# Reordering the query squares, the last tile's weights and the last tile's score turn in an eight-core decoder kernel

## What was changed

Three orders are changed; no work is added except that one run of products which nothing reads is taken away.

- The first of the second half's query squares on ScalarE comes ahead of the first tile's exponentials, where before both the first and the second came behind eight of them.
- On VectorE, the weights of the last tile (tile 3) are scaled one step earlier each: the first half of its heads ahead of the square roots of tiles 0 and 1, the second half ahead of their statistics and of the taking of tile 2's output.
- On TensorE, the last tile's turn and scores come ahead of both halves of the `compress_w1` rows, and the `keep_going` of two products between them is gone. On ScalarE, the copy of the first half's turned rows comes behind the last tile's copy and exponentials.

```diff
@@ cross1_act
                 table_for(act, do, ACT.Exp)
+                queries_act(act, do, 1, (0,))
                 a1.exp(act, do, 0, 0)
-                queries_act(act, do, 1, (0, 1))
+                queries_act(act, do, 1, (1,))
                 a1.exp(act, do, 0, 1)
@@ cross1_dve
                 a1.maxima(dve, do, 3, 1)
+                a1.normalise(dve, do, 3, 0)
                 roots5(dve, do, (0, 1), ())
                 cross1_out(dve, do, (0, 1))
-                a1.normalise(dve, do, 3, 0)
+                a1.normalise(dve, do, 3, 1)
                 x5_stats(dve, do, (0, 1))
                 a1.take(dve, do, 2)
-                a1.normalise(dve, do, 3, 1)
                 last_norms_dve(dve, do)
@@ spline_pe
                 score_pe(pe, 2)
-                spline_in_pe(pe, 0)
-                keep_going(pe, 6, 2)
                 score_turn_pe(pe, 3)
                 score_pe(pe, 3)
+                spline_in_pe(pe, 0)
                 spline_in_pe(pe, 1)
@@ spline_act
                     exp_act(act, do, b)
-                x5_T.act(act, do, 0)
                 score_act(act, do, 3)
                 exp_act(act, do, 2)
                 exp_act(act, do, 3)
+                x5_T.act(act, do, 0)
                 x5_T.act(act, do, 1)
```

## The program it belongs to

```python
def _L1_xattn_ref(x, context, ...):          # 16 heads of 64, 77 context rows and one null row
    xn = layer_norm(x, g_norm)
    q = xn @ Wq
    k, v = jnp.split(ctx @ Wkv, 2, axis=-1)
    ...
    q = l2norm(q) * q_scale
    k = l2norm(k) * k_scale
    sim = jnp.einsum('bhid,bhjd->bhij', q, k) * 8.0
    attn = softmax(sim)
    out = einsum('bhij,bhjd->bhid', attn, v) ... @ Wout
    return layer_norm(out, g_out)

def _L1_ffn_ref(x, ...):
    cluster_scores = xf @ cluster_sigs.T      # 8 clusters
    tile_scores = xf @ sigs.T                 # 64 tiles
    ...                                       # gates by a sigmoid and a table of 8 knots, the best tile of the best cluster
    h = gelu(xf @ compress_w1 + compress_b1)
    comp = tanh(h @ compress_w2 + compress_b2)
    ...                                       # a small spline network with the chosen tile's weights
    return layer_norm(xf + mag * directions[tile_idx] * output_scale)

x = _layernorm(x + _L1_xattn_ref(x, ...))
x = _layernorm(x + _L1_ffn_ref(x, ...))
```

## Baseline

| what | value |
|---|---|
| time, median of 3 runs | 451.35 us (447.49 to 454.47) |
| the profiled execution's own time | 453.14 us |
| its span, slowest of 8 cores (core 6) | 451.4 us |
| spans of the 8 cores | 442.9 to 451.4 us |
| TensorE busy, whole span | 395.2 us (88%) |
| VectorE busy | 303.5 us (67%) |
| ScalarE busy | 218.3 us (48%) |
| granted TensorE clock of core 6, whole span | 0.954 |
| the same at 350 to 358 us | 1.00 |
| the same at 366 to 374 us | 0.58 |
| the same at 380 to 388 us | 0.82 |
| the same at 425 to 432 us | 0.84 |

### Profiler output for the unedited kernel

The page is one execution under the profiler, slowest core; times in us unless marked ns, Lnnn a source line. Parts: engine busy times, 40 slices in busy tenths (PEclk is TensorE's granted clock), DMA queues, the critical chain, the costliest instruction groups (busy, mean ns, idle before and its releaser), DMA issues.

```text
span 451.4 us, 6711 instructions; the slowest of 8 cores (442.9 to 451.4 us)
## 1 busy us (share of the span) xinstructions
PE 395.2 (88%) x2209; PEld 301.1 (67%) x2209; DVE 303.5 (67%) x815; ACT 218.3 (48%) x601; POOL 70.2 (16%) x88
## 2 busy tenths in 40 slices
PE   7997998869888999998898998899999979978750
PEld 3555556769877537878786565688888969956430
DVE  1697894896888967786577888284401426498767
ACT  1486327767545252546793583222223478862300
POOL 8970114332006710001000000000000000001100
PEclk9998999999999998999699999999999978999885
DMA  7830000000005015584000136000000000000001
GB/s 170 201 128 1 1 0 1 1 2 2 0 1 186 1 36 155 84 269 140 3 0 1 38 150 187 0 1 0 2 0 1 0 1 1 0 3 0 0 1 46
DMA packets 22723, 20.51 MB, mean 45 GB/s; under 512 B 10395, under 2 KB 21176, under 8 KB 22176
## 3 DMA queue, kind: packets, MB, share of 16 engines
q1 hardware_dynamic: 22528, 20.04, 15.7%
q0 software_dynamic: 160, 0.04, 0.3%
HBM read 19.51 MB, written 0.56 MB: 44 GB/s over the span
## 4 chain that ended last, share of the span: by engine, by line
PE 46%; DVE 10%; ACT 6%; issue 2%; DVEq 0%; ACTq 0%
PE PS L1741 7%; PE PS L2265 6%; PE PS L2272 6%; PE PS L2351 3%; PE PS L1720 3%; PE PS L2229 3%; ACT sc L1751 2%; PE PS L2880 2%; PE PS L2905 2%; PE PS L1490 1%; DVE sc L1788 1%; PE PS L2360 1%; PE PS L1732 1%; PE PS L1446 1%; PE PS L1451 1%
## 5 line engine op out<-in xcount | busy, mean ns | idle before, releaser
L2265 PE MATMUL PS<-bias,bk 128*128 128x256 f32 x128 | 32.8, 381 | 1.5 <-ACT bias L321 1.5
L2272 PE MATMUL PS<-bv,xvw 128*128 128x256 f32 x128 | 32.9, 379 | 0.0
L2306 ACT ACTIVATE xvw<-PS 128x256 f32<-128x256 f32 x32 | 12.3, 383 | 40.2 <-PE PS L2265 40.1
L2781 POOL TENSOR_TENSOR resid<-xa,bet 128x512 f32<-128x512 f32 x2 | 2.5, 1267 | 167.0 <-DVE xa L2492 167.0
L1751 ACT ACTIVATE sc<-PS,minus_max,rq 128x78 f32<-128x78 f32 x64 | 25.6, 427 | 5.3 <-DVE minus_max L1781 5.3
L2265 PEld LDWEIGHTS PS<-bias,bk 128*128 128x128 f32 x128 | 23.9, 190 | 5.0 <-ACT bias L321 2.0
L2272 PEld LDWEIGHTS PS<-bv,xvw 128*128 128x128 f32 x128 | 24.2, 190 | 3.3
L1741 PE MATMUL PS<-xvw,pT 128*128 128x256 f32 x80 | 21.3, 424 | 1.3 <-ACT pT L1760 1.3
L1741 PEld LDWEIGHTS PS<-xvw,pT 128*128 128x128 f32 x80 | 16.4, 211 | 4.7 <-DVE gram L1908 1.4
L1741 PE MATMUL PS<-O,pT 128*128 128x256 f32 x80 | 18.6, 389 | 0.1
L2315 DVE TENSOR_TENSOR xb<-xa,PS 128x512 f32<-128x512 f32 x2 | 1.4, 688 | 25.7 <-PE PS L2272 25.7
(11 more groups left out here) (525 smaller groups left out, 1004.4 us busy)
## 6 DMA issues: line engine op xcount, KB each, us to landing
bk<-in_L_xattn_Wkv SPq DMA_DIRECT2D x1, 2048.0 KB
bv<-in_L_attn_k SPq DMA_DIRECT2D x1, 2048.0 KB, 14.9
bk<-in_L_attn_kT SPq DMA_DIRECT2D x1, 2048.0 KB, 7.8
bv<-in_L_attn_v SPq DMA_DIRECT2D x1, 2048.0 KB, 9.7
bias<-biasrow SPq DMA_DIRECT2D x8, 154.0 KB, 7.8
ywq<-in_L_ffn_w1T SPq DMA_DIRECT2D x1, 1024.0 KB, 6.6
ywo<-in_L_ffn_w2T SPq DMA_DIRECT2D x1, 1024.0 KB, 9.1
ywq<-in_L_xattn_Wq SPq DMA_DIRECT2D x1, 1024.0 KB, 15.4
```

Of the source, the lines that this page charges most:

```text
L2265: m = pe.matmul(PS[:, 4 + k % 2, 0:W], bk[:, c, n * P:(n + 1) * P], xsT[:, c, half * W:(half + 1) * W], start=c == 0, stop=c == ND - 1)
L2272: m = pe.matmul(PS[:, 6 * half + i, 0:D], gl[:, k % 3, i * P:(i + 1) * P], bv[:, n, :], start=n == 0, stop=n == BC - 1)
```

## A guess before measuring

TensorE was taken to end most waits, but each piece was read from its own wait, with ScalarE becoming the limit at the exponentials. The terms 3.5 + 0.9 + 1.0 = 5.4 us gave about 446.0 us, range 441.5 to 450.5.

## Measured

Run time went up by 0.52%.

The change made the kernel slightly slower: 453.81 us (median of 20 runs) against 451.5 us before, a ratio of 1.0052 with a 95% interval of 1.0036 to 1.0067. On a second chip the same kernel came out level with the kernel before (0.9981, interval 0.9947 to 1.0015). On a third chip most pairs of cores ran for long stretches, mostly from about 24 to 184 us, at a granted clock of 0.81 (the kernel before took 493.58 us there), so of the four kernels run there only the durations of late stages are used, on cores that were not at 0.81 in that stage unless the text says so.

A forecast was written before the change was run, and what follows sets the result against it.

The forecast's parts named there:

- Moving a query square ahead of the first exponentials: Attention: TensorE's 2.63 us wait goes, the third exponentials batch starts about 4.1 us earlier, some 3.5 us of it survives.
- the last tile's weights one step earlier: Last tile: TensorE waits 2.13 us for the weights; they come about 1.9 us earlier, counted as about 0.9 us.
- The last tile's turn and scores ahead of the `compress_w1` rows: Routing at the end: gates start about 3 us earlier after 2.44 us of waiting, but only 1 us counted.
- this limit: Before the one-hot turn: compress rows come later, and 14 unread products that must end first still start only behind them.
- The strongest way to the other side: Routing: TensorE idles more, the 14 products take 12 us at half clock, not 7.97; about 455 us; chance of slower 0.04.

## Review

### Why the prediction was wrong

The forecast was about 446 us, 5.4 us faster, within 441.5 to 450.5; the change took 453.81 us against 451.5. Point by point:

1. *Moving a query square ahead of the first exponentials, and the last tile's weights one step earlier, 3.5 + 0.9 = 4.4 us: nearly right in size, for the square in part by luck.* From the exponentials' table load to the end of the last value product (the attention) a typical core took 52.3 us before, 49.5 with the square alone on four cores (51.2 on the four others), and 48.5 with the weights as well: 2.7 and 1.1, together 3.8 us. TensorE's wait of 2.63 us went away as forecast, and the third batch of exponentials came 4.1 us closer to the first, as forecast. But the sum has no term for the clock, and about 3 of these 4.1 us are the clock's. Before, the clock halved behind that wait on seven of eight cores, and the third batch began 12.5 us after the first; on the one core where it held, it began 9.4 us after it, and with the earlier square 8.5. Where the clock holds, the square brings nothing over the whole attention: that core took 49.2 us, and so did five of eight cores on a third chip with the attention unaltered. A new wait of 2.47 us before the last square's norms, with a shorter spell of half clock behind it, takes the rest back there.

2. *The last tile's turn and scores ahead of the `compress_w1` rows, 1 us gained: this is the step that failed.* The term counted with TensorE's old durations in the routing (the scores, gates and choice of a tile), though the change took away 1.9 us of work there, two products that nothing reads, and let the last turn wait. From the last value product to the end, a core took 41.2 us before and 44.5 to 46.2 us after: 3.3 us or more lost where 1 us was to be gained. **The main cause of the lost gain is TensorE's clock in the routing: 0.50 (1.2 GHz) after the change where it was 1.00 (2.4 GHz).** At the lower level the compress rows take 1.97 us instead of 1.08 and the compress product 1.86 instead of 1.05; the run of seven products that nothing reads behind it, which starts at that level, takes 8.5 to 9.9 us instead of 7.97. With the two unread products put back and nothing else altered, the clock up to the compress product was 1.00 again on all eight cores, the end took 41.4 us on five of them and up to 42.1 on the others, and the whole kernel 448.27 us, beside 451.55 us for the change on the same second chip. The page "TensorE: Matmul & The Clock Gate" of the Trainium skill says of this (section "What's actually happening") that "the default state is throttled, and activity releases the throttle"; the trace agrees, since on one core 1.93 us of products that nothing reads hold the clock at 1.00 where, without them, it fell to 0.50 around 0.95 us of idling.

3. *The order itself is worth nothing.* Even with the clock restored by the two products, the end took 41.4 us at best, against 41.2. The gates did start some 2 us earlier (7.4 us after the last value product and not 9.6), but VectorE then waited 0.97 us for the compress product. On the core read for this, that product ended at 413.4 us, the unread ones behind it held TensorE for 7.7 us more, and the one-hot turn (of the rows that choose a tile) started at 421.14, though its input was ready at 420.04. The prediction saw this limit and still counted 1 us. It gave nothing.

4. *The strongest way to the other side named the right mechanism, in the wrong place, and the sum left it out.* It said that without the two products TensorE idles more and the later run of unread products goes at half clock throughout, 4 us dearer (its "14 products" are 14 rows of seven products). The larger part was lost earlier: from the last value product to the end of the compress product a core took 15.5 to 16.4 us in place of 13.5; the later run lost 0.5 to 1.9 us.

5. *A second clock was not foreseen.* In the profile of the change on the chip where it was first measured, six of eight cores ran from about 381 to 410 us of the attention at a granted clock of 0.81, and the attention took 50.5 to 51.1 us there, not 48.5. Without it the account is -3.8 (attention) + 3.5 (routing) = -0.3 us, and on a chip where no core showed 0.81 the change indeed measured 0.9981. With some 2 us for the 0.81 it is about +2 us, the 2.3 us slower that was first measured. So the half clock in the routing cancels the gain; that the 0.81 tips the sum is worked out from these durations and was not tested by a run of its own. What set off the 0.81 stays open: the change ran with it on one chip and without it on another, and on a third chip it came from about 24 us on, long ahead of every altered line.

The value of squares and weights with the old routing was seen in these parts only (48.5 + 41.2 us), not as a whole time; the old order without the two unread products was not run.

### What to carry to other kernels

Before taking away work that nothing reads, look at what the clock does around it: here 1.9 us of such products saved about 3.3 us. When a wait is taken away, ask how much of its price is the clock behind it: here about 3 of 4.1 us, which a core whose clock holds never paid. When an order is changed so that a short-work stage on TensorE waits more, price every product in it at both clocks, and read the price from rows of the same shape. And an earlier start of one engine is worth only what the last of its inputs allows; here VectorE waited for the compress product, and the one-hot turn for a fixed run of products queued behind that product.

### What the runs showed of the hardware that was not expected

The granted clock has a level between the two that is not a mixture of 1.2 and 2.4 GHz: 0.81, flat, from about 382 to 410 us of core 5, in which 20 value products of the same form took 5.43 us instead of 4.48 (ratio 1.21, and 1/0.81 is 1.23). The page "TensorE: Matmul & The Clock Gate" of the Trainium skill (section "Seeing it yourself") describes a peak-current limit of 13/16 of the clock, 81.2%, and says that it takes a whole die. The level agrees; the extent doesn't: in the same execution cores 0 and 1 of a die stood at 0.81 while cores 2 and 3 of it stood at 1.00. In every profile here it began on both cores of such a pair within 1 us, each core's time counted from its own start. On the third chip each stretch of it that ended inside the program had lasted about 160 us (spells of half clock within it included), whatever was altered in the kernel.

One and the same code also differs from core to core by where the clock happens to fall: the unchanged attention of the kernel before took 49.2 us on one core, 52.3 on six and 53.7 on the slowest, with granted clocks of 1.00, 0.93 and 0.90 in it.
